# Token gathers moved ahead of weight splits on GpSimd, and empty tiles numbered first

### What is the reference?

```python
# x: (4, 512, 512), 2048 tokens of 512; 8 experts, two per token
def _L0_ffn_ref(x, router_scale, gate_w, gate_up, down, per_expert_scale):
    ...
    probs = jax.nn.softmax(logits, axis=-1)
    w, idx = jax.lax.top_k(probs, TOP_K)
    ...
    combine = jnp.zeros((N, E), x.dtype).at[jnp.arange(N)[:, None], idxf].add(wf)
    hh = jnp.einsum('nd,edf->nef', xf, gate_up)
    gate, up = jnp.split(hh, 2, axis=-1)
    act = jax.nn.gelu(gate, approximate=False) * up
    y = jnp.einsum('nef,efd->ned', act, down)
    out = jnp.einsum('ne,ned->nd', combine * per_expert_scale, y)
    return out.reshape(B, L, D)

x = x + _L0_ffn_ref(_L0_cond_ref(x, ...), ...)
x = x + _L1_ffn_ref(_L1_cond_ref(x, ...), ...)
```

### What was edited?

On GpSimd each gather is issued one turn earlier: the gather of tile t+2 stands ahead of `lo_dn` of tile t and the scatter of tile t-2, instead of behind them; scatters and `lo_dn` keep their order among each other. Before the loop three gathers are issued instead of two. In the routing the tile numbers are shifted so that the tiles without tokens come first (counted as expert 0, whose weights are then loaded for tile 0 as before), and the last tile holds tokens; this takes three more small VectorE instructions.

```diff
+        first = sb("first", [P, 1], F32)
...
-            for t in range(XRD):
+            for t in range(XRD + 1):
                 gather_d(t)
+            pl.wait_ge(s_xo, 16 * B)
...
             lo_dn(0, 0)
 
             def stage_d(i):
-                if i >= 1:
-                    scatter_d(2 * i - 2)
-                if 2 * i + 2 < NG:
-                    gather_d(2 * i + 2)
+                if 2 * i + 3 < NG:
+                    gather_d(2 * i + 3)
                 lo_dn(2 * i + 1, 1)
                 if i >= 1:
                     scatter_d(2 * i - 1)
-                if 2 * i + 3 < NG:
-                    gather_d(2 * i + 3)
+                if 2 * i + 4 < NG:
+                    gather_d(2 * i + 4)
                 lo_dn(2 * i + 2, 0)
-
-            pl.wait_ge(s_xo, 16 * B)
+                scatter_d(2 * i)
+
             for i in range(NG // 2):
                 stage_d(i)
-            scatter_d(NG - 2)
             scatter_d(NG - 1)
             pl.wait_ge(d_yo, 16 * NG)
...
                     link(v.tensor_tensor_scan(ends[:, :], one8[:, :], ntile[:, :], 0.0, ALU.mult, ALU.add))
+                    link(v.tensor_copy(first[:, :], ends[:, E - 1:E]))
+                    link(v.tensor_scalar(ends[:, :], ends[:, :], first[:, 0:1], float(NG), ALU.subtract, ALU.add))
                     link(v.tensor_tensor(base[:, :], ends[:, :], ntile[:, :], ALU.subtract))
+                    link(v.tensor_copy(first[:, :], base[:, 0:1]))
...
-                    v.tensor_tensor(vali[:, :], iota_t[:, :], ends[:, E - 1:E].to_broadcast([P, NTAB]), ALU.is_lt)\
+                    v.tensor_tensor(vali[:, :], iota_t[:, :], first[:, 0:1].to_broadcast([P, NTAB]), ALU.is_ge)\
                      .then_inc(s_tab, 1)
```

### What did one profiled run look like?

The page is one execution under the profiler, slowest core; times in us unless marked ns, Lnnn a source line. Parts: engine busy times, 40 slices in busy tenths (PEclk is TensorE's granted clock), DMA queues, the critical chain, the costliest instruction groups (busy, mean ns, idle before and its releaser), DMA issues.

```text
span 1634.0 us, 21726 instructions
## 1 busy us (share of the span) xinstructions
PE 1243.0 (76%) x5989; PEld 1052.4 (64%) x5990; DVE 781.4 (48%) x1311; ACT 564.0 (35%) x1010; POOL 716.1 (44%) x504
## 2 busy tenths in 40 slices
PE   0023628969687797774659999999989999999991
PEld 0023626757575675554549989988878888878881
DVE  8999686886777878421541121121323122222320
ACT  4443422332332433332312232243434343333430
POOL 5665323242323345520133344355566647464561
PEclk9999999989898998875559999999999999999996
DMA  5234222544443556437232234144353525253432
GB/s 200 84 128 129 103 110 52 144 117 131 111 131 100 148 167 192 85 80 228 111 91 77 77 105 112 59 119 122 124 131 130 133 103 149 97 136 110 123 90 32
DMA packets 63767, 190.78 MB, mean 117 GB/s; under 512 B 6800, under 2 KB 14992, under 8 KB 53392
## 3 DMA queue, kind: packets, MB, share of 16 engines
q1 hardware_dynamic: 43472, 143.72, 25.5%
q0 software_dynamic: 17920, 41.95, 13.8%
q10 hardware_dynamic: 2304, 4.20, 0.7%
HBM read 253.02 MB, written 46.92 MB: 184 GB/s over the span
## 4 chain that ended last, share of the span: by engine, by line
PE 42%; issue 24%; DVE 13%; POOL 8%; DMA 7%; PEld 2%; POOLq 1%; ACT 1%; PEldq 0%; DVEq 0%; ACTq 0%; SPq 0%
PE bank L1086 20%; PE bank L1109 19%; DMA out<-yo,idx 3%; DMA out<-yb,idx 3%; POOL xr L559 2%; PE bank L900 2%; POOL out L568 2%; POOL wdn L583 2%; DVE A_nf L1226 1%; DVE A_dd L1220 1%; DVE A_db L1192 1%; DVE A_nf L1192 1%; PEld bank L913 1%; DVE A_nb L1192 1%; POOL wcl L628 1%
## 5 line engine op out<-in xcount | busy, mean ns | idle before, releaser
L628 POOL TENSOR_TENSOR wcl<-wrw,wch 128x1024 fp32r<-128x1024 f32 x128 | 320.3, 2513 | 365.0 <-ACT wch L839 364.9
L1606 DVE SCALAR_TENSOR_TENSOR htl<-bank,hth 128x512 fp32r<-128x512 f32 (+1 forms) x256 | 130.8, 552 | 519.9 <-ACT hth L857 519.9
L857 ACT ACTIVATE hth<-bank 128x512 fp32r<-128x512 f32 (+1 forms) x256 | 111.7, 489 | 447.7 <-PE bank L1086 447.7
L1086 PE MATMUL bank<-XTh,wch 128*128 128x512 f32 (+2 forms) x640 | 228.1, 356 | 16.7 <-issue 7.6
L1086 PE MATMUL bank<-XTh,wcl 128*128 128x512 f32 (+2 forms) x640 | 224.3, 350 | 0.0
L1086 PE MATMUL bank<-XTl,wch 128*128 128x512 f32 (+2 forms) x640 | 224.1, 350 | 0.0
L1109 PE MATMUL bank<-wch,hth 128*128 128x512 f32 x512 | 202.1, 395 | 8.7 <-DVE htl L1606 4.4
L1109 PE MATMUL bank<-wch,htl 128*128 128x512 f32 x512 | 201.2, 393 | 0.0
L1109 PE MATMUL bank<-wcl,hth 128*128 128x512 f32 x512 | 201.0, 393 | 0.0
L1000 PE MATMUL bank<-wgu,xth 128*128 x592 | 180.7, 431 | 21.4 <-issue 15.2
L1000 PEld LDWEIGHTS bank<-wgu,xth 128*128 128x128 f32 x592 | 120.9, 209 | 51.9 <-issue 27.0
(11 more groups left out here) (220 smaller groups left out, 2145.7 us busy)
## 6 DMA issues: line engine op xcount, KB each, us to landing
rgu<-gu SPq DMA_DIRECT2D x42, 2048.0 KB
wrw<-wc SPq DMA_DIRECT2D x64, 1024.0 KB, 4.8
rdn<-dn SPq DMA_DIRECT2D x41, 1024.0 KB
A_kT<-fs_t SPq DMA_DIRECT2D x16, 256.0 KB, 3.0
x_rows<-x SPq DMA_DIRECT2D x4, 1024.0 KB, 6.4
ek_d<-A_ek SPq DMA_DIRECT2D x16, 256.0 KB, 3.4
eu_d<-A_e SPq DMA_DIRECT2D x16, 256.0 KB, 3.6
hbuf<-h_rows SPq DMA_DIRECT2D x4, 1024.0 KB, 4.8
```

The source lines that it names most:

```text
L628: g.tensor_tensor(half_of(wcl, p), half_of(wrw, p), half_of(wch, p).bitcast(F32), ALU.subtract)\
L857: s.activation(hth[p][:, c:c + n], HB[h][:, 0:n], ACT.Relu).then_inc(f_hh, 1)
L1086: last = m.matmul(HB[h][:, 0:n], w1c(w, wp)[:, k, sub * P:(sub + 1) * P], a[:, xp, k, c:c + n], start=(k == 0 and i == 0), stop=(k == KD - ...
L1606: v.scalar_tensor_tensor(htl[p][:, c:c + n], HB[h][:, 0:n], 0.0, hth[p][:, c:c + n].bitcast(F32), ALU.max, ALU.subtract).then_inc(f_hl, 1)
```

### How fast was the old version?

| what | value |
|---|---|
| median time | 1636.89 us |
| profiled execution: time, span | 1635.77 us, 1634.0 us |
| PE / DVE / ACT / POOL busy over the span | 76% / 48% / 35% / 44% |
| chain that ended last | PE 42%, issue 24%, DVE 13%, POOL 8%, DMA 7% |
| matmuls `bank<-wgu,xth` at L1000 | 592, 16 for each tile with tokens: 37 of 40 |
| gathers `xr<-hbuf,idx`, issue to landing | 40, median 4.3 us |

### What was expected?

TensorE was taken to bound stage D, starved by late gathers. 1637 us less 45 for the body, with the empty-tile half a wash, gave 1592 us, range 1568 to 1618 us; faster by over 0.2% had chance 0.90.

### Did it help?

Faster: a run takes 3.9% less time than it did.

| | before | after |
|---|---|---|
| median time (4 runs each) | 1636.49 us | 1572.59 us (1567.72 to 1575.69) |
| ratio, 95% interval | | 0.9609 [0.9574, 0.9643] |
| profiled execution: time, span | 1635.77, 1634.0 us | 1569.62, 1567.9 us |
| PE / DVE / ACT / POOL busy over the span | 76 / 48 / 35 / 44% | 79 / 49 / 36 / 46% |

A forecast was written before the change was run, and what follows sets the result against it.

The forecast's parts named there:

- TensorE bounds stage D where it is not starved, and what starves it are late gathers: Stage D, 513 of 1637 us: TensorE busy 68.1 of 75 us within the first expert, later starved by gather waits.
- About 45 us off the body: Stage D between start and tail: nearly all gather waits there go, about 45 us, so 45 us off.
- a matmul row of 65.5 us and a weight-load row of 9.1 us: Turning a tile's rows in stage D: waits for their gather, 74.6 us together, up to 8.3 us at once.
- 23 us of the sum in the tail: Last 35 us of stage D, TensorE idle 25.3 us: some 23 us of the gather waits counted there.
- VectorE takes back about 10 us, the clock gives back as much: Stage D's body: VectorE costs perhaps 10 us, mostly where experts change; the clock no longer falling returns about as much.
- The numbering is a wash: Empty tiles first: 25 us off the tail, 24 us on at the start, added instructions under 1 us.
- The way to the other side, gather waits that merely turn into waits for other engines: Stage D: waits shift to VectorE and ScalarE, empty tiles cost 36 against 25 us saved; about 1646 us; slower 0.06.
- the ends: Start and tail of stage D: 24 us on at the start, 25 us off the tail.

### Why was the prediction right, and which of its terms were off?

The main cause of the outcome is the place of the gathers in GpSimd's program. With the new order alone, and the empty tiles last as before, the kernel took 1567.4 us against 1633.0 us before (ratio 0.9599, 0.9557 to 0.9641), all of the gain that the whole change measured (1572.6 us, 0.9609). And of the things that stood ahead of a gather it was the weight split, with its wait for ScalarE, on which the loss hangs: with the gathers put back behind the split alone the changed kernel rose to 1606.6 us (its 37 full tiles from 407.0 to 442.1 us); with the scatter alone ahead of them it took 1564.0 us; with both ahead, in the old order, it took 1648.6 us. So the scatter costs nothing by itself, but another 42 us where it stands behind the split.

Point by point:

- *TensorE bounds stage D where it is not starved, and what starves it are late gathers.* Right. Its waits for gathers within the 37 full tiles fell from 56.8 to 0.7 us, and within the first expert it is now busy 73.2 of 75 us. In the kernel before, the gather at the first change of expert went out at 359.1 us, behind a wait of 11.4 us that had nothing to do with it, and its own flight was 4.1 us. The page "DMA: Bandwidth & Descriptors" of the Trainium skill (section "Anatomy of one DMA") says that DMA engines do not wait on semaphores; a wait is made by the issuing sequencer before the DMA is dispatched. The trace is in keeping with it: the delay lay on GpSimd, ahead of the issue.
- *About 45 us off the body.* The mechanism was right, the size was not: the body, the 37 full tiles, gave 57.7 us (464.7 to 407.0). The prediction added a matmul row of 65.5 us and a weight-load row of 9.1 us, but both rows tell of the same waits (ahead of the body 5.6 and 5.8 us, in the tail behind it 3.0 and 3.3), and then it set 23 us of the sum in the tail, where the trace has 3.0. No row shows the 23 us. The two slips partly cancel: 9.1 us counted twice, some 20 us too much taken off for the tail; 56.8 us lay in the body. The idle 25 us of TensorE in the tail were read as waits for gathers; they were a chain through the empty tiles and the serial scatters (TensorE's last matmul there starts at 732.4 us, the last two scatters at 737.7 and 744.2 us).
- *VectorE takes back about 10 us, the clock gives back as much.* Right in kind, and both larger. TensorE's waits for VectorE's product `ga` in the body rose by 17.0 us (5.8 to 22.8), with its smaller waits for VectorE by 19.9; its busy time fell by 13.2 us with the clock (0.91 to 0.95), and short issue gaps by 9.2 us. Idle and busy together: 44.5 plus 13.2 is 57.7 us.
- *The numbering is a wash.* Right for the changed kernel: with the new order, it lengthens the start by 19.4 us (three empty tiles at about 6.5 us, predicted 8), shortens the tail by 18.2 and the tiles by 3.1, and the times with and without it cannot be told apart. It is not a wash with the old order: put in alone it cost 0.9% (1648.6 against 1633.0 us, ratio 1.0066 to 1.0114), because the matmuls' waits for gathers grew, within the 37 full tiles from 56.8 to 69.2 us, and TensorE was busy 5.4 us longer at a lower clock (0.89 instead of 0.91). The prediction had not looked at what the numbering does to the gathers.
- *The way to the other side, gather waits that merely turn into waits for other engines.* It happened for about 20 of the 57 us, the waits for VectorE above. (The sum given for that case, 36 us against 25 us on 1637, comes to 1648 us and not to the 1646 us named.)
- What the prediction did not have: the order alone also made the start 5.1 us and the tail 4.8 us shorter. Of the tail's part 3.0 us is a wait for a gather that is gone, the rest is open; the start is told below.

The measured 1572.6 us lies within the range of 1568 to 1618 us, near its low end; the two terms that were too small are the body, by 12.7 us, and the ends, which gave 8.7 us (14.3 longer, 23.0 shorter) instead of 1.

### What carries over to other kernels?

On an engine that both computes and issues DMAs in program order, a transfer that a busy engine will want goes ahead of the work that waits for a third engine; the wait that stays behind it may be long (here 194.6 us in sum) and cost little. Before taking waits as a gain, split them by stretch, and do not add the matmul and the weight-load row of one wait. Two parts of a change are to be tried one by one: here one part carried everything, and the other alone was a loss.

### What did the runs show of the hardware that was not expected?

VectorE's low half of the first weights took 7.43 us in the kernel before and 2.27 us after, the same instruction on the same data. VectorE and GpSimd in the kernel before:

```profile
239.50 7.43 DVE L1470 TENSOR_TENSOR wgu<-rgu,wgu 128x2048 f32 x1
```

```profile
239.85 4.93 POOL L583 TENSOR_TENSOR wdn<-rdn,wdn 128x512 f32 x4
```

And in the kernel after:

```profile
238.65 2.27 DVE L1472 TENSOR_TENSOR wgu<-rgu,wgu 128x2048 f32 x1
```

```profile
244.24 4.94 POOL L585 TENSOR_TENSOR wdn<-rdn,wdn 128x512 f32 x4
```

Before, GpSimd's split ran from 239.85 to 244.78 us, and VectorE's instruction ended 2.15 us after it, almost its full 2.27 us. For these 2.15 us it was GpSimd that stood still, in a copy of one element that takes 0.18 us after the change:

```profile
244.74 2.24 POOL L585 COPY tick<-tick 1x1 f32<-1x1 f32 x1
```

After, a third gather stands ahead of the split, and the split begins at 244.24 us, when VectorE is done. The other runs agree: in both kernels where the first split stood right behind two gathers (the empty tiles first with GpSimd's old order; the changed kernel with its gathers behind the split) VectorE's instruction took 7.43 us, in both where a third gather stood between (the new order with the empty tiles last; the changed kernel with its gathers behind the scatter) 2.27 us. The numbers fit two engines that block each other in full, VectorE for about 5 us here; no run was made for this alone. The Trainium skill's page "SBUF — State Buffer" (section "SBUF: two separate sides") calls the port pair that VectorE and GpSimd share an exclusive lock, not a split of the bandwidth, for a VectorE instruction with two SBUF inputs against a GpSimd instruction that reads SBUF. The 7.43 and 2.24 us agree with a lock. By that page of the Trainium skill whichever starts first gets the pair for the whole instruction. Here page and trace differ, and the measurement decides: by the profile's starts VectorE's instruction stands 0.35 us ahead of GpSimd's split, and it was VectorE that waited.

This is where the shorter start comes from: with the new order alone, VectorE went on to the first tile's rows 7.8 us after the first gather instead of 13.0, and the first tile's first matmul followed 10.7 us after that gather instead of 15.8. With the empty tiles first the start took 30.1 us in both kernels with a third gather ahead of the split, and 35.4 and 35.7 us in the two without.
